# A transformer layer on eight cores: causal masks and projection biases move from TensorE to VectorE

**Trace summary.** The page is one execution under the profiler, slowest core; times in us unless marked ns, Lnnn a source line. Parts: engine busy times, 40 slices in busy tenths (PEclk is TensorE's granted clock), DMA queues, the critical chain, the costliest instruction groups (busy, mean ns, idle before and its releaser), DMA issues.

```text
span 4401.2 us, 62050 instructions; the slowest of 8 cores (4375.5 to 4401.2 us)
## 1 busy us (share of the span) xinstructions
PE 4069.8 (92%) x19984; PEld 1846.2 (42%) x19984; DVE 2175.6 (49%) x3985; ACT 2024.4 (46%) x1968; POOL 332.8 (8%) x394
## 2 busy tenths in 40 slices
PE   2689998999989967987999999999999999999999
PEld 1444444444444422433344444444444444444444
DVE  2332222222222211266776666666666666666666
ACT  2445454454545555114444544545445455454453
POOL 0000000000000000653210000000000000000000
PEclk9789999999999977998999999999999999999999
DMA  5220211202020053453245162171641521614415
GB/s 119 77 52 14 39 32 21 42 13 40 13 40 16 14 95 115 145 174 113 101 145 145 44 163 77 49 191 44 175 127 48 159 81 49 192 44 115 125 44 168
DMA packets 180165, 380.57 MB, mean 86 GB/s; under 512 B 42448, under 2 KB 50768, under 8 KB 177808
## 3 DMA queue, kind: packets, MB, share of 16 engines
q1 hardware_dynamic: 144752, 242.31, 20.6%
q0 software_dynamic: 35104, 134.31, 11.7%
HBM read 310.16 MB, written 100.01 MB: 93 GB/s over the span
## 4 chain that ended last, share of the span: by engine, by line
PE 81%; DMA 7%; DVE 3%; issue 2%; ACT 1%; SPq 0%; DVEq 0%; POOL 0%; ACTq 0%; POOLq 0%
PE pb L763 51%; PE pqB L148 8%; PE pvB L138 4%; PE sAB L424 4%; PE pb L747 3%; PE oA L446 3%; PE oB L448 2%; DMA DN<-den_scr 2%; DMA den_scr<-OC 1%; PE sAB L429 1%; DMA LR<-x1T_scr 1%; DMA rec_scr<-RD 1%; PE sAB L427 1%; PE sAB L432 1%; PE pqB L151 1%
## 5 line engine op out<-in xcount | busy, mean ns | idle before, releaser
L763 PE MATMUL pb<-X,WV 128*128 128x512 f16 x7168 | 1569.4, 381 | 40.2 <-DVE TM L985 16.4
L763 PEld LDWEIGHTS pb<-X,WV 128*128 128x128 bf16 x7168 | 702.8, 98 | 901.5 <-issue 69.7
L763 PE MATMUL pb<-HV,WV 128*128 128x512 bf16 x3584 | 784.9, 381 | 12.6 <-DVE HV L863 7.6
L497 ACT ACTIVATE EB<-sAB,consts 128x1024 bf16<-128x1024 f32 x448 | 537.2, 1204 | 416.7 <-PE sAB L429 259.8
L1038 ACT ACTIVATE WV<-U8S,consts 128x2048 bf16<-128x2048 uint8 x192 | 383.7, 1998 | 342.8 <-PE pb L763 342.8
L763 PEld LDWEIGHTS pb<-HV,WV 128*128 128x128 bf16 x3584 | 351.3, 98 | 441.3 <-issue 23.9
L148 PE MATMUL pqB<-WQ,XNT 128*128 128x512 bf16 x1792 | 454.2, 387 | 42.8 <-DVE RO L176 42.8
L1029 ACT ACTIVATE WT<-U8S,consts 128x2048 bf16<-128x2048 uint8 x192 | 382.8, 1994 | 47.5 <-DMA U8S<-wffn 47.5
L1053 ACT ACTIVATE SIL<-pb,gs_sb 128x512 f32<-128x512 f32 x256 | 174.2, 684 | 237.3 <-DVE pb L991 123.3
L1072 ACT ACTIVATE ZT<-pb 128x512 f32<-128x512 f32 x192 | 114.6, 597 | 366.8 <-PE pb L763 359.0
L747 PE MATMUL pb<-ATT,WO 128*128 128x512 bf16 x1024 | 232.4, 391 | 45.5 <-DVE XR L828 24.0
(11 more groups left out here) (116 smaller groups left out, 3652.3 us busy)
## 6 DMA issues: line engine op xcount, KB each, us to landing
U8S<-wffn POOLq DMA_DIRECT2D x192, 512.0 KB, 3.6
AR<-x1T_scr SPq DMA_DIRECT2D x256, 256.0 KB, 6.9
x1T_scr<-AR SPq DMA_DIRECT2D x192, 256.0 KB, 5.1
WQ<-wqkv POOLq DMA_DIRECT2D x32, 768.0 KB, 17.4
XB<-x SPq DMA_DIRECT2D x16, 1024.0 KB, 4.9
XR<-xT SPq DMA_DIRECT2D x64, 256.0 KB, 3.1
x1T_scr<-XR SPq DMA_DIRECT2D x64, 256.0 KB, 3.1
LR<-x1T_scr SPq DMA_DIRECT2D x32, 512.0 KB, 6.5
```

The source lines that it names most:

```text
L497: e.activation(EB[:, n % 6, :], sAB[n % 2][:, :], AF.Exp, bias=C_NEG4, scale=C_8TH).then_inc(exped, 1)
L763: i = e.matmul(bank(n, b), WV[:, n % 3, A_OF[m], k * P:(k + 1) * P], src[:, k, B_OF[m], :], start=(m <= 3 and k == 0), stop=(k == 7), skip ...
```

**Timings so far.**

| quantity | value |
|---|---|
| median of three runs | 4407.03 us |
| profiled execution, own time | 4402.94 us |
| its span, slowest core (7) | 4401.2 us |
| spans of the eight cores | 4375.5 to 4401.2 us |
| PE / DVE / ACT / POOL busy | 4069.8 / 2175.6 / 2024.4 / 332.8 us |
| mean granted TensorE clock, core 7 | 0.964 |

**Reference program.**

```python
x = x + out_proj(attention(layernorm(x)))        # 32 heads of 64, T = 2048, D = 2048
x = x + ffn(layernorm(x))                        # 8192 wide, uint8 weights
# attention:
qkv = (x @ Wqkv + b_qkv).reshape(B, S, 3, H, hd)
q = _rope(qkv[:, :, 0], cos, sin); k = _rope(qkv[:, :, 1], cos, sin); v = qkv[:, :, 2]
scores = jnp.einsum('bthd,bshd->bhts', q, k * scale)
scores = jnp.where(causal_mask[None, None], -10000.0, scores)
attn = jax.nn.softmax(scores, axis=-1)
out = jnp.einsum('bhts,bshd->bthd', attn, v).reshape(B, S, D)
return out @ Wout + b_out
```

**Change tried.**

- Masks: the two matmuls of the identity with the mask that followed the scores of each diagonal step are gone. VectorE takes the minimum of the exponentials' 128 diagonal columns of both heads with a matrix of 0 and 3.0e38.
- Biases: the matmul of one row that ended each projection tile (256 columns for V, 512 for Q and K) is gone. The bias is loaded on all partitions as f32, and VectorE adds it where it reads the tile.
- Accumulators: VectorE copies the first of a group, ScalarE the second.
- Stage A: the row sums run a tile further ahead, the square root comes right behind the square, TensorE does the V projection ahead of the next tile's transposes, the tables of cosines and sines lie in DRAM in the order of the load, and the second weight slice is asked for after the fourth tile.
- Stage B: the inversion of a group's sums comes 6 steps behind its end instead of 5, the normalization 11 instead of 8. The loads of the attention output and of the output weights share GpSimd's queue and begin once 56 groups are stored; the very last one is issued in stage C.

```diff
-    RT = at("RT", MAP + 209024, [P, 2, 256], F32)
-    BQ = at("BQ", MAP + 211072, [1, 2, 768], BF16)
+    RT = at("RT", MAP + 209024, [P, 3, 256], F32)
+    BQ = at("BQ", MAP + 24704, [P, 2, 768], F32)
...
     def mm_v(e, j, pv, first, last):
...
-            if dcc < DC:
-                e.matmul(pv, XNT[:, dcc, tt * P:(tt + 1) * P], WQ[:, d % 2, dcc, 512:768],
-                         start=(dcc == 0), stop=False)
-            else:
-                e.matmul(pv, ones_sb[0:1, :], BQ[0:1, d % 2, 512:768],
-                         start=False, stop=True).then_inc(proj_v, 1)
+            i = e.matmul(pv, XNT[:, dcc, tt * P:(tt + 1) * P], WQ[:, d % 2, dcc, 512:768],
+                         start=(dcc == 0), stop=(dcc == DC - 1))
+        if last == DC:
+            i.then_inc(proj_v, 1)
...
     def mm_qk(e, j, pq, first, last):
...
-            if dcc < DC:
-                e.matmul(pq, XNT[:, dcc, tt * P:(tt + 1) * P], WQ[:, d % 2, dcc, 0:512],
-                         start=(dcc == 0), stop=False)
-            else:
-                e.matmul(pq, ones_sb[0:1, :], BQ[0:1, d % 2, 0:512],
-                         start=False, stop=True).then_inc(proj_qk, 1)
+            i = e.matmul(pq, XNT[:, dcc, tt * P:(tt + 1) * P], WQ[:, d % 2, dcc, 0:512],
+                         start=(dcc == 0), stop=(dcc == DC - 1))
+        if last == DC:
+            i.then_inc(proj_qk, 1)
...
-        e.tensor_mul(t1, p4[:, :, 0:2, :], cosb)
-        e.tensor_mul(t2, p4[:, :, 0:2, :], sinb).then_inc(rope_mul, 1)
+        e.tensor_add(u, p4[:, :, 0:2, :], b4[:, :, 0:2, :]).then_inc(biased, 1)
         if j >= 2:
             e.wait_ge(turned, j - 1)
-        e.tensor_copy(st[:, :, 2:4, :], p4[:, :, 2:4, :]).then_inc(rope_read, 1)
+        e.tensor_add(st[:, :, 2:4, :], p4[:, :, 2:4, :], b4[:, :, 2:4, :]).then_inc(rope_read, 1)
+        e.wait_ge(biased, j + 1)
+        e.tensor_mul(t1, u, cosb)
+        e.tensor_mul(t2, u, sinb).then_inc(rope_mul, 1)
...
-        e.tensor_copy(VV[d % 2][:, tt, :, :].rearrange("p a (x e) -> p a x e", x=2)[:, :, :, 0:64],
-                      pv.rearrange("p (a x e) -> p a x e", a=2, x=2)).then_inc(v_copied, 1)
+        e.tensor_add(VV[d % 2][:, tt, :, :].rearrange("p a (x e) -> p a x e", x=2)[:, :, :, 0:64],
+                     pv.rearrange("p (a x e) -> p a x e", a=2, x=2),
+                     BQ[:, d % 2, 512:768].rearrange("p (a x e) -> p a x e", a=2, x=2)
+                     ).then_inc(v_copied, 1)
...
-        e.dma_start(BQ[0:1, d % 2, :], dbqkv[d:d + 1, :]).then_inc(w_loaded[d % 2], 16)
+        e.dma_start(BQ[:, d % 2, :], dbqkv[d:d + 1, :].broadcast_to((P, 768))
+                    ).then_inc(w_loaded[d % 2], 16)
...
                 e.wait_ge(xnt_ready, 2 * (tt + 1))
+                if tt:
+                    e.wait_ge(v_copied, tt)
+                mm_v(e, tt, pvA[:, 0:256], 0, DC)
                 if tt + 1 < TT:
                     turn_tile(tt + 1)
-                if tt:
-                    e.wait_ge(v_copied, tt)
-                mm_v(e, tt, pvA[:, 0:256], 0, DC + 1)
                 if tt >= 2:
                     e.wait_ge(rope_read, tt - 1)
-                mm_qk(e, tt, pqA[tt % 2][:, :], 0, DC + 1)
+                mm_qk(e, tt, pqA[tt % 2][:, :], 0, DC)
...
+            sums(1)
+            e.memset(V1[:, :, :, :], 1.0)
+            e.wait_ge(consts_loaded, 16 * 7)
             for tt in range(TT):
                 if tt + 1 < TT:
-                    sums(tt + 1)
                     coefs(tt + 1)
+                if tt + 2 < TT:
+                    sums(tt + 2)
+                if tt == 0:
+                    e.wait_ge(w_loaded[0], 16 * 5)
                 copy_v(e, tt, pvA[:, 0:256])
                 if tt >= 1:
                     rope(e, tt - 1, pqA[(tt - 1) % 2])
...
-            def normalize(tt):
+            def root(tt):
                 par = tt % 2
                 e.wait_ge(n1_var, tt + 1)
                 e.activation(stat(par, 6), stat(par, 5), AF.Sqrt, bias=C_EPS
                              ).then_inc(n1_std, 1)
+
+            def normalize(tt):
+                par = tt % 2
                 if tt >= 2:
...
             square(0)
+            root(0)
             normalize(0)
             for tt in range(TT):
                 if tt + 1 < TT:
                     square(tt + 1)
+                    root(tt + 1)
...
             load_w(e, 0)
+            e.wait_ge(n1_xn, 4)
             load_w(e, 1)
...
+        def mask(e, n):
+
+            off = step_off(n)
+            blk = EB[:, n % 6, :].rearrange("p (h f) -> p h f", h=2)[:, :, off:off + P]
+            e.wait_ge(exped, n + 1)
+            e.tensor_tensor(blk, blk, maskb[:, :][:, None, :].broadcast_to((P, 2, P)),
+                            op=ALU.min).then_inc(masked, 1)
...
-                diag = kt >= 4 * qg
                 e.matmul(ps[:, off:512], k[0:64, :], q[0:64, off:512],
-                         start=True, stop=not diag, skip_group_check=True)
-                if diag:
-                    e.matmul(ps[:, off:off + P], identb[:, :], maskb[:, :],
-                             start=False, stop=True, skip_group_check=True)
-                i = e.matmul(ps[:, 512 + off:1024], k[64:128, :], q[64:128, off:512],
-                             start=True, stop=not diag, skip_group_check=True)
-                if diag:
-                    i = e.matmul(ps[:, 512 + off:512 + off + P], identb[:, :], maskb[:, :],
-                                 start=False, stop=True, skip_group_check=True)
-                i.then_inc(scored, 1)
+                         start=True, stop=True, skip_group_check=True)
+                e.matmul(ps[:, 512 + off:1024], k[64:128, :], q[64:128, off:512],
+                         start=True, stop=True, skip_group_check=True).then_inc(scored, 1)
 
             def values(n):
                 fc, qg, kt = STEPS[n]
                 d, pair = divmod(fc, 2)
                 off = step_off(n)
-                e.wait_ge(exped, n + 1)
+                if n in MASKED:
+                    e.wait_ge(masked, MASKED[n] + 1)
+                else:
+                    e.wait_ge(exped, n + 1)
                 e.wait_ge(v_copied, TT * d + kt + 1)
                 if kt == 0 and n:
+                    e.wait_ge(oa_copied, 4 * fc + qg)
                     e.wait_ge(o_copied, 4 * fc + qg)
...
-                    e.activation(OC[0:65, g % 2, 0, :], oA[0:65, :], AF.Identity)
                     e.activation(OC[0:65, g % 2, 1, :], oB[0:65, :], AF.Identity
                                  ).then_inc(o_copied, 1)
...
-            inverts = {END[g] + 5: g for g in range(NG)}
-            norms = {END[g] + 8: g for g in range(NG)}
-            for n in range(NS + 10):
+            inverts = {END[g] + 6: g for g in range(NG)}
+            norms = {END[g] + 11: g for g in range(NG)}
+            for n in range(NS + 11):
                 j, s = TT + n // 5, n % 5
...
+                if n - 3 in END:
+                    g = END.index(n - 3)
+                    e.wait_ge(av_step, n - 2)
+                    if g >= 2:
+                        e.wait_ge(normed, g - 1)
+                        e.wait_ge(den_out, 16 * (g - 1))
+                    e.tensor_copy(OC[0:65, g % 2, 0, :], oA[0:65, :]).then_inc(oa_copied, 1)
+                if n - 1 in MASKED:
+                    mask(e, n - 1)
...
         def b_gpsimd(e):
-            for d in range(2, ND):
-
-                e.wait_ge(proj_qk, TT * (d - 1))
-                load_w(e, d)
-            e.wait_ge(proj_qk, NJ)
-            for h in range(DC):
-                e.dma_start(WO[:, h, :, :].rearrange("p k j -> p (k j)"), dwout[:, h, :]
-                            ).then_inc(wo_in[h // 4], 16)
+            late = []
+            for fc in range(FC - 2):
+                late.append((0, fc))
+                if fc % 2 == 1:
+                    late.append((2, fc // 2))
+            for fc in range(FC - 2):
+                late.append((1, fc))
+                if fc % 2 == 1 and fc < 13:
+                    late.append((2, 7 + fc // 2))
+            for n in range(NS):
+                d, s = divmod(n, 80)
+                if s == 5 and 2 <= d + 2 < ND:
+
+                    e.wait_ge(rope_read, TT * (d + 1))
+                    load_w(e, d + 2)
+                if d == ND - 1 and s == 2:
+
+                    e.wait_ge(rope_read, NJ)
+                    e.wait_ge(av_step, 80 * d)
+                    for par in range(2):
+                        e.wait_ge(att_out[par], 32 * (NG - 8) // 2)
+                if d == ND - 1 and s >= 3 and late:
+                    load_late(e, *late.pop(0))
+            e.wait_ge(att_out[0], 32 * (NG // 2 - 1))
+            e.wait_ge(att_out[1], 32 * (NG // 2 - 1))
+            load_late(e, 0, FC - 2)
+            load_late(e, 0, FC - 1)
+            load_late(e, 1, FC - 2)
+            for h in range(13, DC):
+                load_late(e, 2, h)
 
...
-            def load_att(fc, tg):
```

(85 more changed lines are left out.)

**Estimate beforehand.** The prediction took TensorE to bound stage B. From 4407 us it took off 104 (masks), 58 (biases), 75 (stage A), 10 (last steps) and added 15 (VectorE): 4175, leaned to 4185 us, range 4120 to 4270.

**Effect.** Faster: a run takes 6.4% less time than it did.

The kernel after takes 4122.43 us (median of 4 runs, lowest 4114.57) beside 4440.23 us for the kernel before in the same comparison (lowest 4396.95). The ratio is 0.936, 95% interval 0.932 to 0.940. The profiled execution took 4114.57 us, its slowest core (2) has a span of 4113.0 us, 288.2 us less than the slowest core before.

The account below looks back on a forecast made before the run.

Parts of the forecast that it names:

- Masks: 224 diagonal steps beside projections: masks cost TensorE the overlap of the score pair, 0.46 us a step, 104 us gained.
- Biases: Projection tiles: the bias holds TensorE 0.31 us for Q and K, 0.21 for V; 58 us gained over 112 tiles.
- Stage A: First stage: new order removes most of TensorE's 63.3 us wait for normalized tiles, earlier start adds a little; 75 us together.
- VectorE's waits: Masks now sit behind VectorE's waits for DRAM transfers, which already reach TensorE for 42.8 us; 15 us added back.
- The last 80 steps: Steps before the output projection, bound by ScalarE and transfers: loads begin later, about the same bytes; 10 us gained.
- the sum of 4175 us: Whole kernel: 4407 - 104 - 58 - 75 - 10 + 15 = 4175 us.
- The lean of 10 us upwards: Stage B: small waits of the denser stage move the forecast from 4175 up to 4185 us.
- The strongest way to the other side: Each of 256 masked steps blocks on VectorE behind a slow transfer about 1 us, returning some 250; near 4430 us.

**Why the prediction was right, and where its terms were off.**

The main cause of the gain: TensorE bounded the attention with projections, and the matmuls that left it had cost far more than their columns. That stretch went from 1294.4 to 1122.8 us, 171.6 of the 288.2 us. Putting the masks alone back in their place made it 78.4 us longer, putting the biases alone back 56.1. The next largest part is the first stage, where the new order gave 75.2 us and the earlier start 26.3.

**Masks: right, in size and in mechanism.** The prediction said that a mask between two 64-row scores costs the overlap of the pair, 0.46 us a step and 104 us in all. The steps of the kernel after against those before give 0.47 us. With the masks put back alone TensorE spent 99.8 us more outside its waits for VectorE. With the same matmuls put behind the pair the stretch was only 14.9 us longer than without any. So most of the mask's gain is not the move to VectorE: 63.5 of the 78.4 us come back by the order of two matmuls. The prediction counted the 224 diagonal steps beside projections and left out the 32 among the last 80 steps.

**Biases: right in kind, too small.** The prediction took 0.31 and 0.21 us, from the bias's own start to the next, and got 58 us. It missed that the bias also starts 0.10 us later behind the matmul ahead of it. With the bias on TensorE, five matmuls and the bias took 1.50 us against 1.09 without; for V it was 0.32 us. That is 112 x 0.73 = 82 us by the timeline and 72.5 us by the run with the biases put back. The one-row matmul and the 64-row scores share this trait: here every change between a matmul over all rows and one over fewer added about 0.10 us (with 512 columns the next matmul started 0.22 us later where the kind stayed the same, and 0.31 or 0.32 where it changed). With a mask behind each half of the scores the sequence has two more such changes (0.2), the second score alone (0.22) and two masks' columns (0.12), which is the 0.55 us of a full diagonal step within 0.01. The Trainium skill, page "TensorEngine Tiling (Array Packing)", section "Key Properties", says that different tiles of the array work in parallel and that a change of the tiling mode drains TensorE; the trace agrees with the first, the two scores starting at the same time (606.82 and 606.82 with the masks behind the pair), and is in line with the second, as each change cost about 0.10 us; a drain as such shows in no row.

**VectorE's waits: right.** The prediction gave 15 us back for masks behind VectorE's waits for DRAM. TensorE's waits for VectorE in the stretch rose from 52.1 us (42.8 for the rope, 9.3 for the copy of V) to 63.6 us. They are mostly one wait of 9 to 11 us in each of five weight loads, where the 4 KB of the sums landed 10.9 us behind their issue (in the load at 336 us) and not 3.1. VectorE sits behind that transfer, and whatever stands next in its order is named as the one TensorE waits for: the rope before, the accumulator's copy after, V's copy and the masks once ScalarE copies both accumulators. With both accumulators copied by ScalarE the kernel took 4129.95 us, some 10 us more than after, so the copy side by side is worth little by itself, and TensorE's waits for VectorE stayed at 62.8 us.

**Stage A: right in place, too small.** The prediction had 75 us for the new order and the earlier start together. The order alone is 75 us: with it put back the stretch was 216.7 us, as before, against 141.1. The earlier start is another 26.3 us. The prediction's reason for it, that the sums no longer wait for the small constants, is worth about 6.5 us, since TensorE's first transposes still wait for them, until 36.69 us. The rest is that the constants landed 20 us earlier (VectorE's wait for them ended at 56.47 us before). With the old layout of the tables and VectorE's wait both put back, that wait ended at 39.41 us and the transposes started only 9.2 us later than after. So 17.1 us come from neither. The order also keeps TensorE at work: the granted clock of the stretch, a mix of its two levels of 1.2 and 2.4 GHz, was 0.78 before, 0.96 after and 0.74 with the order put back, where TensorE again waited 15 times, 72.1 us in all, for normalized tiles. About the same number of matmuls (813 and 828 on record) kept it busy for 110.0 us after and 141.7 with the order put back, so I estimate that some 30 of the 75 us are matmuls at the higher level. The Trainium skill, page "TensorE: Matmul & The Clock Gate", section "HAM oscillation — how this bites in real kernels", warns of such clock loss from gaps in TensorE's work; these clocks agree.

**The last 80 steps: a small miss.** The prediction took 10 us off for transfers and nothing for TensorE's own work; the stretch lost 23.2 us. TensorE's waits in it hardly changed in sum: the one for the attention output fell from 21.4 to 1.6 us and those for the accumulators' copies from 38.6 to 15.3, but its waits for VectorE's masks are 39.2 us, where there were none. What fell is its busy time, from 100.1 to 78.8 us. The masks of these 32 diagonal steps are a part of it: with the masks alone put back between the halves of the scores the stretch took 150.9 us, 9.6 more than after, at a busy time of 99.8; with the same matmuls behind the pair it took 140.4. No run separates the new loads from the rest here. The largest waits of the stretch, two before and one after:

```profile
PE oA L446 <- ACT OC L506: 38.6, 8, 19.0
PE pb L747 <- DMA ATT<-att_scr: 21.4, 1, 21.4
PE oA L470 <- DVE EB L437: 39.2, 11, 22.1
```

Taken together the sum of 4175 us was 52 us above the measured 4122: biases 24 (82 against 58), stage A and start 26, last steps 13, against 8 us by which the later stages grew, and small terms. The lean of 10 us upwards for small waits of the denser stage found nothing there: TensorE's waits for VectorE grew by 11.5 us, less than the 15 already in the sum. The errors do not cancel much, as nearly all terms were too small. The forecast of 4185 us was 63 us too high, the measured 4122.43 us lie just above the lower end of its range, 4120, and two of the runs (4114.57 and 4118.37 us) below it, so that the time fell inside the range is in part luck. The strongest way to the other side, a wait of 1 us at every masked step, did not come: in the attention with projections TensorE waited for masks 10 times, 11.6 us in all.

What stays open: the undone parts add up to 134.5 us of the 171.6 (172 of 183 us when the waits for VectorE are taken out, since each undone part alone also relieved VectorE), and whether the 17.1 us of the start come from the later weight slice.

**What to carry to other kernels.**

Read what a matmul costs from the start of the one ahead of it to the start of the one behind it, both with and without it, not from its columns or its duration: a narrow one between two 64-row matmuls cost 0.55 us where its columns cost 0.12. Before work is moved to another engine, try the order: two masks behind the pair instead of within it gave back 63.5 of the 78.4 us that the masks within it cost. And where an engine waits in program order for a transfer, the name in the waits is only what stands behind it; here, moving that piece moved the name and not the time (63.6 us of waits, then 62.8).

**What the runs showed of the hardware.**

- A change between a matmul over 128 rows and one over 64 rows or one row cost about 0.10 us each way (0.31 from a 512-column matmul over 128 rows to a score and 0.32 from a 512-column score to a matmul over 128 rows, 0.22 between two over 128 rows); two 64-row matmuls on the two halves of the rows started together and took 0.32 us for both.
- The same two tables of 128 KB each landed 48.5 and 51.7 us behind their issue in the old layout, 12.3 and 16.7 us in the new one; with the old layout and the second weight slice held back, they took 32.9 and 33.9 us.
- A transfer of 4 KB landed 10.9 us behind its issue while a weight slice of 3 MB was loading, and 3.1 us while none was.
